# Attention on eight cores: transposes and products ahead of the scores in each round, and a psum bank moved from the scores to the transposes

## The chip, the cores and the metric

One Trainium2 chip, all 8 cores, each running the same program on its own data. Core c takes batch c // 2 and the even or the odd rows of its 2048 tokens: it holds keys and values of all 2048 and computes 1024 output rows. The metric is the device time of the slowest core in microseconds (us).

## What is computed

A transformer layer: layer norm, causal attention with 16 heads of 128, output projection and residual; then layer norm, a router that picks 4 of 16 experts, the experts' gated feed-forward and a shared one, and residual. The part that matters here:

```python
q = jnp.einsum('btc,hcd->bhtd', x, Wq) + bq[None, :, None, :]
k = jnp.einsum('btc,hcd->bhtd', x, Wk) + bk[None, :, None, :]
v = jnp.einsum('btc,hcd->bhtd', x, Wv) + bv[None, :, None, :]
scores = jnp.einsum('bhtd,bhsd->bhts', q, k) * scale
probs = jax.nn.softmax(scores + causal, axis=-1)
y = jnp.einsum('bhts,bhsd->bhtd', probs, v)
```

## The kernel before

The stages run one after another: layer norm into ln1T (transposed, bf16), attention, output projection (L529), second layer norm and router, then 17 experts (L679, L707), each computed for all rows.

Attention loops over 16 heads, and in a head over 8 strips k of 128 query rows. Strip k sees 256 (k+1) keys. Its work is in four helpers:

- `s_front(k)`: for each chunk of up to 512 keys a matmul of q against k into a bank of psS (L368), a clamp at 90 on VectorE (L386; for the last 256 keys L381, which also adds the mask, with L376 for the rest of a last chunk of 512), and the exponential on ScalarE into psb with its row sum (L391). Chunks rotate over the four banks of psS. Strips 0 to 7 have 1, 1, 2, 2, 3, 3, 4 and 4 chunks.
- `s_back(k)`: sum and reciprocal on VectorE (L404, L407), and the scaling of the whole strip psb in place on ScalarE (L411).
- `pt_part(k)`: 2 (k+1) transposes of 128x128 on TensorE, up to eight in a group, into psPT (L424), and one copy for each group on ScalarE into ptb (L429). From k = 4 on there are two groups. psPT is one bank, so that the second group waits for the copy of the first.
- `pv_part(k, h)`: 2 (k+1) matmuls of v against ptb into psPV (L437), and for every fourth strip a copy to YT (L444).

In a round k of the loop the order is s_front(k), s_back(k-1), pt_part(k-2), pv_part(k-3). Behind strip 7 come s_back(7), the projections of the next head (`projall`: ten groups of 16 matmuls, L347, into two buffers psP, each evicted by ScalarE, L351), the weight loads for the head after (L470), and a tail: pt_part(6), pv_part(5), pt_part(7), pv_part(6), pv_part(7), and `vtrans`, two groups of eight transposes of v through psPT (L459) with copies into vsb (L463).

Each engine takes its queue in this written order. The class Sched puts waits in where a token, such as ("psPT", 0), was last written or read by another engine. psum has eight banks: psP 2, psS 4, psPT 1, psPV 1.

Of the kernel before, what the change touches and what calls it, by code (L numbers as in the profile page):

```python
# [7 lines left out]
F32 = mybir.dt.float32  # L8
BF16 = mybir.dt.bfloat16
# [142 lines left out]
def build_program():  # L152
    nc = bass.Bass("TRN2", target_bir_lowering=False)
# [23 lines left out]
    with ExitStack() as top:  # L177
# [11 lines left out]
        with ExitStack() as sAB:  # L189
# [3 lines left out]
            with ExitStack() as s1:  # L193
# [125 lines left out]
                with ExitStack() as at:  # L319
                    EA = at.enter_context  # L320
# [4 lines left out]
                    psb = [EA(nc.sbuf_tensor(f"psb{s}", [128, 2048], BF16)) for s in range(3)]  # L325
                    ptb = [EA(nc.sbuf_tensor(f"ptb{s}", [128, NCT, HD], BF16)) for s in range(2)]
                    psP = [EA(nc.psum_tensor(f"psP{j}", [128, 512], F32)) for j in range(2)]
                    psS = EA(nc.psum_tensor("psS", [128, 2048], F32))
                    psPT = [EA(nc.psum_tensor("psPT0", [128, 1024], BF16))] * 2
                    psPV = EA(nc.psum_tensor("psPV", [128, 512], F32))  # L330

                    lnr = ln1T[:].rearrange("p c (k w) -> p c k w", w=256)
                    rb = [0]
# [21 lines left out]
                    def s_front(k):  # L355
                        par = k % 2
                        pb = k % 3
                        base = 12 * par
                        L = 256 * (k + 1)
                        widths = [512] * (L // 512) + ([256] if L % 512 else [])  # L360
                        nchunks = len(widths)
                        off = 0
                        for ci, w in enumerate(widths):
                            bk = rb[0] % 4
                            rb[0] += 1
                            S.group("pe",
                                    [lambda e, bk=bk, w=w, off=off, k=k:
                                     e.matmul(psS[:, bk * 512:bk * 512 + w],  # L368
                                              qt[:, k * 128:(k + 1) * 128],
                                              kt[:, off:off + w], start=True, stop=True)],  # L370
                                    reads=[("qt", k // 4), ("kt", off // 512)], writes=[("psS", bk)])
                            if ci == nchunks - 1:
                                mo = bk * 512 + w - 256
                                if w == 512:
                                    S.op("dve", lambda e, bk=bk:
                                         e.tensor_scalar(psS[:, bk * 512:bk * 512 + 256],  # L376
                                                         psS[:, bk * 512:bk * 512 + 256],
                                                         90.0, None, ALU.min),
                                         reads=[("psS", bk)], writes=[("psS", bk)])
                                S.op("dve", lambda e, mo=mo:  # L380
                                     e.scalar_tensor_tensor(psS[:, mo:mo + 256], psS[:, mo:mo + 256],  # L381
                                                            90.0, mask_sb[:], ALU.min, ALU.add),
                                     reads=[("psS", bk), ("mask",)], writes=[("psS", bk)])
                            else:
                                S.op("dve", lambda e, bk=bk, w=w:
                                     e.tensor_scalar(psS[:, bk * 512:bk * 512 + w],  # L386
                                                     psS[:, bk * 512:bk * 512 + w],
                                                     90.0, None, ALU.min),
                                     reads=[("psS", bk)], writes=[("psS", bk)])
                            S.op("act", lambda e, bk=bk, w=w, off=off, base=base, ci=ci, pb=pb:  # L390
                                 e.activation(psb[pb][:, off:off + w], psS[:, bk * 512:bk * 512 + w], AF.Exp,  # L391
                                              bias=cst[:, 2:3], scale=1.0,
                                              accum_out=st_at[:, base + 5 + ci:base + 6 + ci]),
                                 reads=[("psS", bk), ("cst",)], writes=[("psb", pb), ("sum", par, ci)])
                            off += w
# [19 lines left out]
                    def pt_part(k):  # L415
                        pb = k % 3
                        tb = k % 2
                        nkc = 2 * (k + 1)
                        for ri, r in enumerate(range(0, nkc, 8)):
                            pt = psPT[ri % 2]  # L420
                            pttok = ("psPT", 0)
                            n = min(8, nkc - r)
                            fns = [lambda e, j=j, r=r, pb=pb, pt=pt:
                                   e.transpose(pt[:, (j - r) * 128:(j - r + 1) * 128],  # L424
                                               psb[pb][:, j * 128:(j + 1) * 128], ident[:])
                                   for j in range(r, r + n)]
                            S.group("pe", fns, reads=[("psb", pb), ("ident",)], writes=[pttok])
                            S.op("act", lambda e, r=r, n=n, tb=tb, pt=pt:
                                 e.copy(ptb[tb][:, r:r + n, :],  # L429
                                        pt[:, 0:n * 128].rearrange("p (a b) -> p a b", b=128)),  # L430
                                 reads=[pttok], writes=[("ptb", tb)])

                    def pv_part(k, h):
                        tb = k % 2
                        nkc = 2 * (k + 1)
                        fns = [lambda e, j=j, k=k, nkc=nkc, tb=tb:
                               e.matmul(psPV[:, (k % 4) * 128:(k % 4 + 1) * 128],  # L437
                                        vsb[:, j, :], ptb[tb][:, j, :],
                                        start=(j == 0), stop=(j == nkc - 1))
                               for j in range(nkc)]  # L440
                        S.group("pe", fns, reads=[("vsb",), ("ptb", tb)], writes=[("psPV",)])
                        if k % 4 == 3:
                            S.op("act", lambda e, h=h, k=k:
                                 e.copy(YT[:, h, (k - 3) * 128:(k + 1) * 128], psPV[:]),  # L444
                                 reads=[("psPV",)], writes=[("yt",)])
# [9 lines left out]
                    def vtrans(h):  # L455
                        for ri, r in enumerate(range(0, 16, 8)):
                            pt = psPT[ri % 2]
                            pttok = ("psPT", 0)
                            fns = [lambda e, j=j, r=r, pt=pt: e.transpose(pt[:, (j - r) * 128:(j - r + 1) * 128],  # L459
                                                                          vtt[:, j * 128:(j + 1) * 128], ident[:])  # L460
                                   for j in range(r, r + 8)]
                            S.group("pe", fns, reads=vtt_toks + [("ident",)], writes=[pttok])
                            S.op("act", lambda e, r=r, pt=pt: e.copy(vsb[:, r:r + 8, :],  # L463
                                                                     pt[:].rearrange("p (a b) -> p a b", b=128)),
                                 reads=[pttok], writes=[("vsb",)])
# [7 lines left out]

                    projall(0)
                    vtrans(0)
                    prefetch(1)
                    for h in range(NH):
                        for k in range(NST):
                            s_front(k)
                            if k >= 1:  # L480
                                s_back(k - 1)
                            if k >= 2:
                                pt_part(k - 2)
                            if k >= 3:
                                pv_part(k - 3, h)
                        s_back(7)
                        if h + 1 < NH:
                            projall(h + 1)
                            if h + 2 < NH:
                                prefetch(h + 2)  # L490
                        pt_part(6)
                        pv_part(5, h)
                        pt_part(7)
                        pv_part(6, h)
                        pv_part(7, h)
                        if h + 1 < NH:
                            vtrans(h + 1)
# [331 lines left out]
```

## Time and profile before

| | us |
|---|---|
| median of the runs (2) | 5053.6 |
| lowest, highest | 5014.83, 5092.37 |
| the profiled execution's own time | 4576.85 |
| its span on the slowest core (core 1) | 4575.2 |
| spans of the eight cores | 4567.7 to 4575.2 |
| granted TensorE clock, mean of a core | 0.921 to 0.925 |

Over the span TensorE (PE) is busy 3933.2 us (86%), VectorE (DVE) 948.7, ScalarE (ACT) 962.6, GpSimd (POOL) 88.0. PEld is the loading of weights into TensorE, beside the matmuls. Lines are those of the kernel before. The eight cores do the same, so one is read. A row of the timeline gives start, duration, engine, line, operation, and in brackets how long the engine sat idle before it and who released it; several instructions in a row are merged (x8).

### The profile page before, as it was taken

To read this page: it belongs to the slowest core of one execution; us is meant where nothing else is said; L and a number is where in the kernel's file an instruction comes from. 1 tells how busy PE (TensorE), PEld (TensorE's weight loads), DVE (VectorE), ACT (ScalarE), POOL (GpSimd) and SP (SyncE) were. 2 spreads that over 40 slices of the span, in tenths; PEclk is the share of its full clock that TensorE was granted. 3 is DMA by queue.
4 is the path that set the end of the run, shared out by engine and by line. 5 is a ranking of instruction groups with operands and counts; after the bars stand their busy time and mean duration, and the time that the engine had idled before them with its cause. 6 is when DMAs were issued, how large, how long until landed. Compare 5 with 4: busy or idle time off the path is not lost.

```text
span 4575.2 us, 50217 instructions; the slowest of 8 cores (4567.7 to 4575.2 us)
## 1 busy us (share of the span) xinstructions
PE 3933.2 (86%) x19553; PEld 1868.9 (41%) x19553; DVE 948.7 (21%) x1709; ACT 962.6 (21%) x1555; POOL 88.0 (2%) x129
## 2 busy tenths in 40 slices
PE   2767667677675729999999999999999999999999
PEld 2333334333333314444444444444444444444444
DVE  5121111211111131221221211212212212112122
ACT  3464554545543030000000000000000000000000
POOL 0000000000000000000000000000000000000000
PEclk9878778787786959999999999999999999999999
DMA  6201101011005420652552562462463363264261
GB/s 198 65 15 24 19 15 28 15 23 20 15 14 78 72 37 6 105 86 40 96 95 40 87 106 42 74 111 43 69 111 52 60 111 61 50 111 73 38 111 74
DMA packets 74100, 284.41 MB, mean 62 GB/s; under 512 B 2960, under 2 KB 11408, under 8 KB 69776
## 3 DMA queue, kind: packets, MB, share of 16 engines
q0 software_dynamic: 68832, 247.61, 32.6%
q1 hardware_dynamic: 5040, 33.58, 2.2%
q8 instruction: 165, 2.70, 0.2%
q14 instruction: 63, 0.52, 0.0%
HBM read 520.39 MB, written 8.39 MB: 116 GB/s over the span
## 4 chain that ended last, share of the span: by engine, by line
PE 62%; DVE 1%; ACT 1%; DMA 1%; issue 0%; POOL 0%; DVEq 0%; ACTq 0%; POOLq 0%
PE psD L707 21%; PE psG L679 21%; PE psU L679 21%; DMA ebr_sb<-ebr 1%; DVE g_sb L694 1%; ACT lnb L649 0%; PE psL L654 0%; ACT L637 0%; DVE X2T L659 0%; DVE bnr L626 0%; DVE bnr L632 0%; DVE bnr L630 0%; DVE bnr L628 0%; ACT st_ln L637 0%; ACT st_ln L640 0%
## 5 line engine op out<-in xcount | busy, mean ns | idle before, releaser
L707 PE MATMUL psD<-wd_b,g_sb 128*128 128x512 bf16 x4352 | 944.7, 379 | 35.8 <-DVE g_sb L694 35.8
L679 PE MATMUL psG<-X2T,wg_b 128*128 128x512 bf16 x4352 | 946.0, 379 | 0.0
L679 PE MATMUL psU<-X2T,wu_b 128*128 128x512 bf16 x4352 | 944.9, 379 | 0.0
L690 ACT ACTIVATE g_sb<-psG,cst 128x512 bf16<-128x512 f32 x272 | 186.9, 687 | 2611.9 <-PE psG L679 2611.8
L707 PEld LDWEIGHTS psD<-wd_b,g_sb 128*128 128x128 bf16 x4352 | 423.4, 98 | 557.2 <-issue 51.6
L679 PEld LDWEIGHTS psG<-X2T,wg_b 128*128 128x128 bf16 x4352 | 426.0, 98 | 514.2 <-issue 1.6
L679 PEld LDWEIGHTS psU<-X2T,wu_b 128*128 128x128 bf16 x4352 | 425.9, 98 | 513.4
L694 DVE TENSOR_TENSOR g_sb<-psU,g_sb 128x512 bf16<-128x512 f32 x272 | 188.2, 692 | 1681.5 <-PE psU L679 1681.5
L721 DVE SCALAR_TENSOR_TENSOR x_res<-psD,c_all,x_res 128x512 f32<-128x512 f32 x512 | 384.4, 751 | 540.4 <-PE psD L707 540.4
L424 PE MATMUL psPT<-ident,psb 128*128 128x128 bf16 x1152 | 128.9, 267 | 349.9 <-ACT ptb L429 309.8
L424 PEld LDWEIGHTS psPT<-ident,psb 128*128 128x128 bf16 x1152 | 92.8, 118 | 424.3 <-issue 420.6
L381 DVE SCALAR_TENSOR_TENSOR psS<-psS,mask_sb 128x256 f32<-128x256 f32 x128 | 54.9, 429 | 830.0 <-PE psS L368 822.6
L347 PE MATMUL psP<-ln1T,wvb 128*128 128x512 bf16 x1024 | 223.6, 379 | 0.0
L347 PE MATMUL psP<-ln1T,wkb 128*128 128x512 bf16 x1024 | 223.6, 379 | 0.0
L391 ACT ACTIVATE psb<-psS,cst 128x512 bf16<-128x512 f32 (+1 forms) x320 | 206.9, 647 | 40.8 <-DVE psS L386 10.4
L411 ACT ACTIVATE psb<-psb,cst,st_at 128x256 bf16<-128x256 bf16 (+7 forms) x128 | 171.1, 1336 | 0.0
L429 ACT COPY ptb<-psPT 128x1024 bf16<-128x1024 bf16 (+1 forms) x192 | 151.9, 791 | 74.7 <-PE psPT L424 74.7
L386 DVE TENSOR_SCALAR psS<-psS 128x512 f32<-128x512 f32 x192 | 124.8, 695 | 202.0 <-PE psS L368 201.8
L529 PE MATMUL psW<-wo_b,YT 128*128 128x512 bf16 x512 | 119.1, 387 | 42.4 <-DMA wo_b<-wo 42.4
L347 PEld LDWEIGHTS psP<-ln1T,wkb 128*128 128x128 bf16 x1024 | 100.1, 98 | 121.2
L347 PEld LDWEIGHTS psP<-ln1T,wvb 128*128 128x128 bf16 x1024 | 100.2, 98 | 120.8
L347 PE MATMUL psP<-ln1T,wqb 128*128 128x512 bf16 x512 | 135.8, 428 | 1.7 <-PEq L124 1.7
(95 smaller groups left out, 1275.3 us busy)
## 6 DMA issues: line engine op xcount, KB each, us to landing
wg_b<-wgt POOLq DMA_DIRECT2D x16, 4096.0 KB, 28.1
wu_b<-wut POOLq DMA_DIRECT2D x16, 4096.0 KB, 27.9
wd_b<-wdt POOLq DMA_DIRECT2D x32, 2048.0 KB, 22.6
xsl<-xkv SPq DMA_DIRECT2D x16, 1024.0 KB, 5.9
wqb<-wq POOLq DMA_DIRECT2D x16, 512.0 KB, 5.1
wkb<-wk POOLq DMA_DIRECT2D x16, 512.0 KB, 5.1
wvb<-wv POOLq DMA_DIRECT2D x16, 512.0 KB, 5.1
x_res<-xkv SPq DMA_DIRECT2D x8, 1024.0 KB, 19.0
```

The costliest lines, as they stand in the source:

```text
L347: e.matmul(p[:], w[:, ct, :], rhs, start=(ct == 0), stop=(ct == NCT - 1)))
L386: e.tensor_scalar(psS[:, bk * 512:bk * 512 + w], psS[:, bk * 512:bk * 512 + w], 90.0, None, ALU.min),
L391: e.activation(psb[pb][:, off:off + w], psS[:, bk * 512:bk * 512 + w], AF.Exp, bias=cst[:, 2:3], scale=1.0, accum_out=st_at[:, base + 5 + ...
L411: e.activation(psb[pb][:, 0:L], psb[pb][:, 0:L], AF.Identity, bias=cst[:, 1:2], scale=st_at[:, base + 10:base + 11]),
L424: e.transpose(pt[:, (j - r) * 128:(j - r + 1) * 128], psb[pb][:, j * 128:(j + 1) * 128], ident[:])
L429: e.copy(ptb[tb][:, r:r + n, :], pt[:, 0:n * 128].rearrange("p (a b) -> p a b", b=128)),
L529: fns = [lambda e, m=m, ct=ct, sl=sl: e.matmul(psW[m][:], YT[:, ct, m * 128:(m + 1) * 128], wo_b[sl][:, ct, :], start=(ct == 0), stop=Fals ...
L679: e.matmul(p[:], w[:, ct, mi * 128:(mi + 1) * 128], X2T[:, ct, th * 512:(th + 1) * 512], start=(ct == 0), stop=(ct == NCT - 1))
L690: S.op("act", lambda e, p=p, mi=mi: e.activation(g_sb[:, mi, :], p[:], AF.Silu, bias=cst[:, 1:2], scale=1.0), reads=[ptok, ("cst",)], writ ...
L694: S.op("dve", lambda e, p=p, mi=mi: e.tensor_tensor(g_sb[:, mi, :], p[:], g_sb[:, mi, :], ALU.mult), reads=[ptok, ("gsb", mi)], writes=[(" ...
L707: e.matmul(p[:], g_sb[:, ic, mtl * 128:(mtl + 1) * 128], wd_b[:, ic, co * 512:(co + 1) * 512], start=(ic == 0), stop=(ic == 7))
L721: e.scalar_tensor_tensor(x_res[:, mt, co * 512:(co + 1) * 512], p[:], c_all[:, mt, e_i:e_i + 1], x_res[:, mt, co * 512:(co + 1) * 512], AL ...
```

## The change

Three things, all in attention. psS loses a bank and its chunks rotate over three. psPT gets a second bank, and the two groups of `pt_part` and of `vtrans` alternate between them with tokens of their own. In the loop over strips pt_part(k-2) and pv_part(k-3) are moved ahead of s_front(k) and s_back(k-1). The tail is written as before.

```diff
-                    psS = EA(nc.psum_tensor("psS", [128, 2048], F32))
-                    psPT = [EA(nc.psum_tensor("psPT0", [128, 1024], BF16))] * 2
+                    psS = EA(nc.psum_tensor("psS", [128, 1536], F32))
+                    psPT = [EA(nc.psum_tensor(f"psPT{j}", [128, 1024], BF16)) for j in range(2)]
@@ s_front
-                            bk = rb[0] % 4
+                            bk = rb[0] % 3
@@ pt_part, and the same in vtrans
                             pt = psPT[ri % 2]
-                            pttok = ("psPT", 0)
+                            pttok = ("psPT", ri % 2)
@@ the loop over strips
                         for k in range(NST):
-                            s_front(k)
-                            if k >= 1:
-                                s_back(k - 1)
                             if k >= 2:
                                 pt_part(k - 2)
                             if k >= 3:
                                 pv_part(k - 3, h)
+                            s_front(k)
+                            if k >= 1:
+                                s_back(k - 1)
                         s_back(7)
```

## Rows read from the trace of the kernel before

**Rows 1.** Busy time by stretch: attention, experts, one head's softmax, projections, tail.

```profile
core 1: us, PE busy (x) PEld busy (x) DVE busy (x) ACT busy (x) POOL busy (x), PEclk, DMA share, GB/s
149.00:1427.00 1278.00, 897.24 (x5280) 484.16 (x5280) 226.88 (x640) 679.62 (x1175) 22.80 (x44) 0.79 0.11 18
...
1700.00:4575.00 2875.00, 2826.97 (x13088) 1277.30 (x13088) 603.21 (x844) 194.84 (x281) 52.02 (x64) 1.00 0.43 74
...
806.10:839.90 33.80, 15.81 (x96) 9.47 (x94) 14.18 (x40) 28.93 (x58) 0.00 (x0) 0.52 0.00 1
839.90:875.60 35.70, 35.70 (x164) 15.82 (x162) 0.00 (x0) 8.01 (x10) 1.06 (x2) 0.98 0.18 30
875.60:888.50 12.90, 8.03 (x90) 7.12 (x89) 0.00 (x0) 5.91 (x7) 0.53 (x1) 0.74 0.25 42
```

**Rows 2.** TensorE's waits, whole execution: us, times, longest.

```profile
PE psPT L424 <- ACT ptb L429: 309.8, 143, 5.7
```

**Rows 3.** Timeline, TensorE, softmax of one head.

```profile
809.42 0.37 PE L424 MATMUL psPT<-ident,psb 128*128 128x128 bf16 x2 [2.48 <-ACT psb L411]
...
818.96 1.01 PE L424 MATMUL psPT<-ident,psb 128*128 128x128 bf16 x8 [1.63 <-ACT ptb L429]
819.77 0.85 PE L437 MATMUL psPV<-ptb,vsb 128*128 128x128 bf16 x6
820.41 1.70 PE L368 MATMUL psS<-kt,qt 128*128 128x512 bf16 x4
...
830.46 1.91 PE L368 MATMUL psS<-kt,qt 128*128 128x512 bf16 x4
...
839.92 8.21 PE L347 MATMUL psP<-ln1T,wqb 128*128 128x512 bf16 x32
```

**Rows 4.** Timeline, VectorE, strip 7 of that head.

```profile
831.20 1.90 DVE L386 TENSOR_SCALAR psS<-psS 128x512 f32<-128x512 f32 x3 [7.50 <-PE psS L368]
833.01 0.42 DVE L376 TENSOR_SCALAR psS<-psS 128x256 f32<-128x256 f32 x1
833.53 0.43 DVE L381 SCALAR_TENSOR_TENSOR psS<-psS,mask_sb 128x256 f32<-128x256 f32 x1
```

**Rows 5.** Timeline, ScalarE, the same head's softmax.

```profile
808.59 0.59 ACT L411 ACTIVATE psb<-psb,cst,st_at 128x256 bf16<-128x256 bf16 x1
809.12 0.69 ACT L391 ACTIVATE psb<-psS,cst 128x512 bf16<-128x512 f32 x1
...
826.63 1.65 ACT L411 ACTIVATE psb<-psb,cst,st_at 128x1536 bf16<-128x1536 bf16 x1
...
832.00 0.69 ACT L391 ACTIVATE psb<-psS,cst 128x512 bf16<-128x512 f32 x1 [0.65 <-DVE psS L386]
832.59 0.19 ACT L391 ACTIVATION_READ_ACCUMULATOR psb<-psS,cst 128x1 f32 x1
...
835.46 1.87 ACT L411 ACTIVATE psb<-psb,cst,st_at 128x1792 bf16<-128x1792 bf16 x1
...
839.63 2.10 ACT L411 ACTIVATE psb<-psb,cst,st_at 128x2048 bf16<-128x2048 bf16 x1
844.62 0.69 ACT L351 ACTIVATE qt<-psP,bqt_s 128x512 bf16<-128x512 f32 x1 [2.89 <-PE psP L347]
```

**Rows 6.** Timeline, TensorE, the same head's tail.

```profile
877.70 0.49 PE L424 MATMUL psPT<-ident,psb 128*128 128x128 bf16 x6 [1.50 <-ACT ptb L429]
...
879.34 1.01 PE L424 MATMUL psPT<-ident,psb 128*128 128x128 bf16 x8 [0.48 <-ACT ptb L429]
881.71 1.01 PE L424 MATMUL psPT<-ident,psb 128*128 128x128 bf16 x8 [1.35 <-ACT ptb L429]
882.52 3.68 PE L437 MATMUL psPV<-ptb,vsb 128*128 128x128 bf16 x30
...
888.04 0.61 PE L459 MATMUL psPT<-ident,vtt 128*128 128x128 bf16 x8 [1.40 <-ACT vsb L463]
```

**Rows 7.** Timeline, all engines, the last head's end and the output projection's start.

```profile
1409.02 1.87 ACT L411 ACTIVATE psb<-psb,cst,st_at 128x1792 bf16<-128x1792 bf16 x1
...
1425.36 0.59 ACT L444 CAST YT<-psPV 128x512 bf16<-128x512 f32 x1 [2.50 <-PE psPV L437]
...
1449.82 5.00 PE L529 MATMUL psW<-wo_b,YT 128*128 128x512 bf16 x16 [24.55 <-DMA wo_b<-wo]
```

## What I expect, and how it is worked out

> **What bounds the kernel now.** I read the busy time by stretch first. The attention part, 149 to 1427 us, is 1278 us of the execution, and the experts behind it, 2875 us, have TensorE busy for 2827 us [rows 1]; the change does not touch them, so only attention is at stake. One head there is about 82 us and has three stretches [rows 1]: the softmax (806.1 to 839.9), where ScalarE is busy 28.93 of 33.8 us and TensorE works at 0.52 of its clock; the projections of the next head (to 875.6), where TensorE is busy all the time; and a tail (to 888.5), where neither is full. The longest waits of TensorE say which buffer is short: 309.8 us in 143 waits are transposes into psPT held up by ScalarE's copies out of it [rows 2]. But a TensorE wait costs only where ScalarE idles too. In the softmax the rows of ScalarE follow one another nearly without a gap [rows 5], so there TensorE's waiting is cover, not loss. In the tail both wait in turns.
>
> Names: X is the start of the first exponential of strip 7; F(k) the scores and exponentials of strip k, B(k) its scaling pass on ScalarE, P(k) transposes and copies, V(k) the product with v.
>
> **What the order does.** Before, ScalarE's queue in one round holds exp(k), B(k-1), copies P(k-2). P(k-2) needs a scaling one round old, so TensorE transposes while ScalarE is busy with exp(k) and B(k-1). After, the queue holds exp(k), B(k-1), and then, in the next round, copies P(k-1), which need the scaling just finished. Behind them in TensorE's queue stand V(k-2) and the scores F(k+1), behind those VectorE's clamp, and behind that exp(k+1). So at each of six boundaries (strips 2 to 7) ScalarE ends a scaling and the whole chain is in the open. Its pieces:
> - scaling end to first transpose: B(0) ends at 808.59+0.59 = 809.18, the transpose starts at 809.42: 0.24 us [rows 3, 5].
> - transposes: eight take 0.81 us until V starts, 0.10 each; V: six take 0.64, 0.107 each [rows 3].
> - scores to clamp: 830.46 to 831.20, 0.74; the clamp 0.70, and ScalarE 0.10 later at 832.00 [rows 3 to 5].
>
> The six boundaries hold 2+4+6+8+10+12 = 42 transposes (4.2 us) and 0+2+4+6+8+10 = 30 products (3.2), and six times 0.24+0.74+0.70+0.10 = 1.78 (10.7): 18.1 us per head. The second bank is already used here: the second group of P(4) and P(5) goes without waiting for a copy, and the copies (1.0 us at most each) lie beside V and the scores. Before, the same distances, from the end of the scaling of strip k-2 to exp(k), are -0.06 at strip 2 (809.12 against 809.18) and 3.72 at strip 7 (832.00 against 826.63+1.65); the four between, read in the same way, are 0.16, 0.36, 0.59 and 0.79 [rows 5] (the first and the last of the six stand there). Sum 5.6. **X comes 12.5 us later in each head.**
>
> **What it gives back ahead of the projections.** Before, these stand behind P(5) and V(4), which wait in the queue for copies that lie behind exp(7) and B(6): they start at 839.92, 7.92 us after X = 832.00 [rows 3, 5]. After, only the scores of strip 7 stand ahead. Here the third psS bank counts: chunk 3 needs chunk 0's bank, free at X+0.78 (832.59+0.19), then 0.24 for the handover and 0.43 for the matmul (the four scores take 1.91 with their fill): the projections start at X+1.45. That is **6.5 us earlier against X**. ScalarE then still has a backlog to X+7.3 (B(6) starts at X+3.46, 1.77 on, then B(7) 2.10), 5.9 us behind the projections' start; the first q group asks for it 4.7 us after that start (844.62 against 839.92), and its buffer is wanted again only at 8.2 us (32 matmuls in 8.21) [rows 3, 5]. The eviction ends at about 6.6. So 1.6 us of cover remain, and the backlog is priced at nothing; without the cover it costs what it exceeds. The same psS bank inside a strip: chunk 3's clamp pair, 0.42 and 0.43 with a start-to-start of 0.52 [rows 4], ends by X+0.78+0.24+0.74+0.52+0.43+0.10 = X+2.8, which is when its exponential is due (three of 0.92): nothing.
>
> **The tail.** Four waits of TensorE, 1.50+0.48+1.35+1.40 = 4.73 us, are for the one psPT buffer [rows 6]. With two, the groups of one tile follow each other; only the first group of P(7) still waits some 0.3 for the first copy of P(6). That gives 4.4 us. V(6) and V(7) run at 3.68 us for 30, 0.12 each, the lower level (1.2 GHz); without the pauses the clock, 0.98 in the projections just before [rows 1], may stay at 2.4 GHz for V(6), up to 1.2 us more before V(7) has to wait for copies. I take half: **5.0 us less**.
>
> Here the Trainium skill bears on the change. Perfetto Trace Analysis, section Matmuls, says that independent matmul groups should rotate through PSUM banks, so that one group's evacuation overlaps the next group's matmuls. By the rule the 309.8 us of waiting would be open to gain; by the rows only the tail's four waits a head are, since the others lie beside a busy ScalarE.
>
> **Sum.** Per head +12.5-6.5-5.0 = +1.0 us, fifteen heads: +15. The last head has no projections: before, from X to the end of its last copy are 1425.36+0.59-(1409.02-3.46) = 20.4 us [rows 7]. After, B(7) ends at X+7.3, its P(6) copies end at 8.2 and 8.9, P(7) is transposed from 8.5 and copied until 11.5, V(7) takes 0.25+1.8, the copy 0.7: X+14.3, 6.1 less. So +12.5-6.1 = +6.4. The first v transposes, ahead of head 0, give 0.9 (no second wait). In all **+20 us**. The output projection starts behind a weight load that waits for attention's end (24.55 us idle [rows 7]), so nothing behind takes it up. On the profiled execution's own 4576.9 us this is 4597 (+0.4%). The median of the runs shown, 5053.6, is 477 us above that execution, and the two runs lie 39 us to either side of it; no row says where that time is. I add the 20 us there: **5074 us**.
>
> **Bounds.** The tail's clock: 9 us either way (0.6 in 15 heads). The start of the projections at the lower level: 32 matmuls in 8.21 us are 1.3 above the 0.215 each of the rest (27.5 us for 128) [rows 1, 3]; if this surcharge doubles, +20. Below: none of it. With the runs' scatter of 39 the forecast's own range is 5026 to 5142.
>
> **Rivals.**
> - *Faster: the exposure is hidden after all.* If ScalarE found other work at the boundaries, 12.5 us a head go away: 15 x -11.5, -6.1 and -0.9 are -180 us, 4874. This is where the rotation rule of the Trainium skill (the same section) would lead. For it: the 309.8 us. Against: ScalarE takes its queue in order in every row, and nothing stands between B(k-1) and copies P(k-1). Chance 0.05.
> - *The clock stays up in the softmax.* TensorE's part of the exposure (4.2+3.2, and 0.3 of each score) halves: 5.5 us a head, 88 in sixteen, in all -68: 4986, still no change by 2%. Against: 0.52 there now, and TensorE gets more pauses. Chance 0.08.
> - *Slower: each boundary costs more than the rows of an overlapped chain show*, since five handovers now come one behind another with empty queues. Each us more at the 96 boundaries is 96 us: at one us, 5170. It decides from 0.84 us a boundary on (101 us less the 20). For it: no row shows this chain in the open. Against: the tail's waits do show three of the handovers, 0.1 to 0.25 us each. Chance 0.15.
> - *The forecast*, 0.72.
>
> A measurement of this kernel can tell about 2% from no change, 101 us. Faster 0.05, same 0.72+0.08 = 0.80, slower 0.15. The range leaves out the first and third rival and takes in the second: 4985 to 5145.
>
> **What would show it.** In the profile after: ScalarE's waits for psPT (L429) and for the clamp (L386) at every strip of every head, in the softmax about 12 us more idle; TensorE's wait for the scaling (L411) in place of the wait for the copies (L429), at all strips instead of one a head; projections starting about 1.5 us after X; v transposed about 5 us sooner after the projections' end; head period near 83 us. Wrong if the period falls below 80 or rises above 88, or if the first q eviction delays the third projection group.

## The result, and the profile after

| | before | after |
|---|---|---|
| median of all runs, us | 4749.7 (18 runs) | 4596.1 (19 runs) |
| the profiled execution's own time | 4576.85 | 4594.69 |
| spans of the eight cores | 4567.7 to 4575.2 | 4572.6 to 4593.1 |
| start of attention's last copy (L444), mean of eight cores | 1422.0 | 1436.7 |
| one head, mean of 15 heads and 8 cores | 81.87 | 82.51 |

The ratio is 1.0031, interval 1.0021 to 1.0042: 14 us slower, no change by the bound of 2%. The medians can't be compared as they stand, since in some executions of either kernel the cores of one die or both have a lower granted clock and the time is up to 700 us longer; the ratio is that of the others, and so is each one below.

A head is taken from the first scaling of one head to that of the next (L411 at 256 columns). The stretches of one head after, on core 1 (busy us and count of each engine, PEclk the granted clock): the softmax from the first exponential to X, the projections, and the tail up to the next head's first exponential.

```profile
core 1: us, PE busy (x) PEld busy (x) DVE busy (x) ACT busy (x) POOL busy (x), PEclk, DMA share, GB/s
813.20:850.10 36.90, 15.05 (x89) 9.15 (x89) 10.75 (x30) 23.96 (x49) 0.00 (x0) 0.54 0.00 0
851.30:886.10 34.80, 34.80 (x161) 15.60 (x161) 1.41 (x6) 11.86 (x17) 1.06 (x2) 1.00 0.18 31
886.10:895.10 9.00, 5.96 (x92) 5.06 (x89) 1.20 (x3) 6.82 (x9) 0.53 (x1) 1.00 0.36 60
```

These stretches are not cut where those of [rows 1] are: there the softmax runs on to the projections' start, and the tail ends at the next head's first scores. In the kernel before, the stretch from the first exponential to X of the head in [rows 1] reads:

```profile
807.30:832.00 24.70, 12.31 (x66) 6.90 (x67) 11.01 (x31) 21.49 (x47) 0.00 (x0) 0.50 0.00 1
```

ScalarE was busy there for 21.5 of 24.7 us and is now for 24.0 of 36.9: its idle time went from 3.2 to 12.9 us. The tail, up to the next first exponential, went from 14.05 us to 8.92. TensorE's longest wait in attention (us, times, longest), which answers to [rows 2]:

```profile
PE psPT L424 <- ACT psb L411: 359.4, 97, 4.6
```

and those of ScalarE:

```profile
ACT ptb L429 <- PE psPT L424: 109.3, 97, 1.5
ACT psb L391 <- DVE psS L386: 73.5, 96, 1.0
```

The wait for the copies (309.8 us) is nearly gone (12.3 us are left), and one for the scaling stands in its place. ScalarE's two waits come 96 or 97 times: six strips in sixteen heads. In before, the whole execution shows 74.7 and 10.4 us for the same two.

ScalarE's timeline at strips 5 and 7 of one head (start, duration, line, and the idle time before), against [rows 5]:

```profile
829.02 1.23 ACT L411 ACTIVATE psb<-psb,cst,st_at 128x1024 bf16<-128x1024 bf16 x1
831.60 1.01 ACT L429 COPY ptb<-psPT 128x1024 bf16<-128x1024 bf16 x1 [1.35 <-PE psPT L424]
833.48 0.69 ACT L391 ACTIVATE psb<-psS,cst 128x512 bf16<-128x512 f32 x1 [0.87 <-DVE psS L386]
...
844.34 1.65 ACT L411 ACTIVATE psb<-psb,cst,st_at 128x1536 bf16<-128x1536 bf16 x1
847.35 1.74 ACT L429 COPY ptb<-psPT 128x1024 bf16<-128x1024 bf16 x2 [1.35 <-PE psPT L424]
850.08 0.69 ACT L391 ACTIVATE psb<-psS,cst 128x512 bf16<-128x512 f32 x1 [0.99 <-DVE psS L386]
...
853.01 0.69 ACT L391 ACTIVATE psb<-psS,cst 128x512 bf16<-128x512 f32 x1 [0.30 <-DVE st_at L404]
...
853.69 3.85 ACT L411 ACTIVATE psb<-psb,cst,st_at 128x1792 bf16<-128x1792 bf16 x2
857.45 0.67 ACT L351 ACTIVATE qt<-psP,bqt_s 128x512 bf16<-128x512 f32 x1
```

and TensorE's of the same head, against [rows 3, 6]:

```profile
830.50 1.01 PE L424 MATMUL psPT<-ident,psb 128*128 128x128 bf16 x8 [4.06 <-ACT psb L411]
831.30 0.84 PE L437 MATMUL psPV<-ptb,vsb 128*128 128x128 bf16 x6
831.94 1.49 PE L368 MATMUL psS<-kt,qt 128*128 128x512 bf16 x3
...
846.25 1.44 PE L424 MATMUL psPT<-ident,psb 128*128 128x128 bf16 x12 [3.75 <-ACT psb L411]
847.48 1.27 PE L437 MATMUL psPV<-ptb,vsb 128*128 128x128 bf16 x10
848.55 1.41 PE L368 MATMUL psS<-kt,qt 128*128 128x512 bf16 x3
851.11 0.38 PE L368 MATMUL psS<-kt,qt 128*128 128x512 bf16 x1 [1.16 <-ACT psb L391]
851.33 7.39 PE L347 MATMUL psP<-ln1T,wqb 128*128 128x512 bf16 x32
...
886.18 0.94 PE L424 MATMUL psPT<-ident,psb 128*128 128x128 bf16 x14
...
888.28 0.61 PE L424 MATMUL psPT<-ident,psb 128*128 128x128 bf16 x8 [0.49 <-ACT ptb L429]
889.22 0.61 PE L424 MATMUL psPT<-ident,psb 128*128 128x128 bf16 x8 [0.33 <-ACT ptb L429]
...
892.29 1.06 PE L459 MATMUL psPT<-ident,vtt 128*128 128x128 bf16 x16
```

At strip 5 one reads the chain in the open: the scaling ends at 830.25, transposes from 830.50, copy from 831.60, scores from 831.94, exponential at 833.48; 3.23 us, in which ScalarE works for 1.01. At strip 7 the twelve transposes run without a wait between the groups, the fourth score waits for its bank (1.16), and the projections start at 851.33, 1.25 us after X = 850.08. The 16 transposes of v are one piece.

### The profile page after: what moved, and what is told of

It reads as the page before. It is cut to its first block, busy times and chain, and to the rows that moved or that the text cites. A ratio compares the mean times of both kernels' runs of the same rounds, so it can differ in the third digit from the quotient of the medians.

```text
span 4593.1 us, 50108 instructions; the slowest of 8 cores (4572.6 to 4593.1 us)
## 1 busy us (share of the span) xinstructions
PE 3912.6 (85%) x19553; PEld 1853.7 (40%) x19553; DVE 953.6 (21%) x1709; ACT 975.2 (21%) x1555; POOL 88.0 (2%) x129
## 4 chain that ended last, share of the span: by engine, by line
PE 62%; DVE 1%; ACT 1%; DMA 1%; issue 0%; POOL 0%; DVEq 0%; ACTq 0%; POOLq 0%
PE psD L707 21%; PE psG L679 20%; PE psU L679 20%; DMA ebr_sb<-ebr 1%; DVE g_sb L694 1%; ACT lnb L649 0%; PE psL L654 0%; ACT L637 0%; DVE X2T L659 0%; DVE bnr L626 0%; DVE bnr L632 0%; DVE bnr L630 0%; DVE bnr L628 0%; ACT st_ln L637 0%; ACT st_ln L640 0%
## 5 line engine op out<-in xcount | busy, mean ns | idle before, releaser
L411 ACT ACTIVATE psb<-psb,cst,st_at 128x256 bf16<-128x256 bf16 (+7 forms) x128 | 169.5, 1336 | 0.0
L368 PE MATMUL psS<-kt,qt 128*128 128x512 bf16 (+1 forms) x320 | 137.7, 540 | 37.2 <-ACT psb L391 36.0
```

The costliest lines, as they stand in the source:

```text
L368: e.matmul(psS[:, bk * 512:bk * 512 + w], qt[:, k * 128:(k + 1) * 128], kt[:, off:off + w], start=True, stop=True)],
L411: e.activation(psb[pb][:, 0:L], psb[pb][:, 0:L], AF.Identity, bias=cst[:, 1:2], scale=st_at[:, base + 10:base + 11]),
```

## The experiments

The kernels are called by their first two letters where that is plain. The question is whether a small result is the sum of large terms with different signs or of small ones. So the parts are run apart. A head (mean of 15 heads and the cores of one execution) is given beside each ratio, since it is read from the trace and does not hang on the rest of the kernel.

| kernel | order of the round | psS / psPT banks | head, us | ratio to before |
|---|---|---|---|---|
| before | old | 4 / 1 | 81.87 | 1 |
| after | new | 3 / 2 | 82.51 | 1.0031 (1.0021 to 1.0042) |
| e1_banks_only | old | 3 / 2 | 71.59 | 0.9652 (0.9631 to 0.9674) |
| e2_order_only | new | 4 / 1 | 88.84 | 1.0248 (1.0218 to 1.0278) |
| e3_score_bank_only | old | 3 / 1 | 81.91 | 1.0009 (0.9997 to 1.0022) |
| e4_start_held | new, projections behind P(6), V(5) | 3 / 2 | 88.73 | 1.0237 (1.0207 to 1.0267) |
| e5_order_to_strip4 | new to strip 4 | 3 / 2 | 76.88 | 0.984 (from 2 runs) |
| e6_v_in_softmax | old, v projections at strips 4 to 7 | 3 / 2 | 61.44 | 0.9316 (0.9298 to 0.9335) |
| e7_tail_bank_only | old | 3 / 2, second in the tail only | 78.43 | 0.9908 (0.9858 to 0.9958) |
| e8_order_at_strip7 | new at strip 7 | 3 / 2 | 71.7 | see there |

The same heads can be cut into four stretches: from the first scaling to X, from X to the projections' start, the projections, and from their end to the next first scaling (us, means over the 15 heads and the cores):

| kernel | to X | to the projections | projections | tail |
|---|---|---|---|---|
| before | 23.42 | 7.93 | 36.14 | 14.39 |
| after | 35.89 | 1.28 | 35.37 | 9.97 |
| e1_banks_only | 21.63 | 3.76 | 36.23 | 9.97 |
| e2_order_only | 39.03 | 0.16 | 35.93 | 13.71 |
| e4_start_held | 36.01 | 8.49 | 36.22 | 8.00 |
| e5_order_to_strip4 | 27.46 | 3.79 | 35.67 | 9.97 |
| e7_tail_bank_only | 23.54 | 8.00 | 36.93 | 9.97 |
| e8_order_at_strip7 (six cores) | 24.83 | 1.34 | 35.59 | 9.97 |

### The banks without the order

```diff
 # against the changed kernel
                         for k in range(NST):
+                            s_front(k)
+                            if k >= 1:
+                                s_back(k - 1)
                             if k >= 2:
                                 pt_part(k - 2)
                             if k >= 3:
                                 pv_part(k - 3, h)
-                            s_front(k)
-                            if k >= 1:
-                                s_back(k - 1)
```

> The old order of the round (scores first) with the new banks: three for psS, two for psPT. Theory S (the result is a sum of three terms, read from the two traces: exposure +12.2 us a head, earlier projections -6.7 to -7.5, tail -5.1): no exposure here. At strip 7 the second group of P(4) no longer waits, so that X comes 2.0 us sooner; P(5) and V(4) need no copy made in the meantime, so that projections start at about X+3.8 instead of X+7.9; the tail gives 5.1. That is -11.3 us a head, about -175 in all: 4405 us against 4580, ratio 0.962. Theory N (TensorE's waits for psPT are covered wherever ScalarE is busy, only the tail counts): -5 a head, -80 in all, 4500, ratio 0.983. If neither bank matters: 4580.

Measured: 4420.7 us, ratio 0.9652, a head of 71.59 us; 10.3 us a head less than before (11.3 expected). X comes 1.8 us sooner (2.0 expected), the projections 4.2 sooner against X (4.1), and the tail gives 4.4 where 5.1 stood: most of the miss is the tail. Theory N is out. ScalarE's timeline at strips 6 and 7:

```profile
809.75 1.66 ACT L411 ACTIVATE psb<-psb,cst,st_at 128x1536 bf16<-128x1536 bf16 x1
811.30 1.51 ACT L429 COPY ptb<-psPT 128x1024 bf16<-128x1024 bf16 x2
812.71 0.59 ACT L444 CAST YT<-psPV 128x512 bf16<-128x512 f32 x1
813.19 0.70 ACT L391 ACTIVATE psb<-psS,cst 128x512 bf16<-128x512 f32 x1
```

and TensorE's behind it:

```profile
814.24 0.58 PE L368 MATMUL psS<-kt,qt 128*128 128x512 bf16 x1 [3.13 <-ACT psb L391]
814.62 1.48 PE L424 MATMUL psPT<-ident,psb 128*128 128x128 bf16 x12
815.89 1.27 PE L437 MATMUL psPV<-ptb,vsb 128*128 128x128 bf16 x10
816.96 8.73 PE L347 MATMUL psP<-ln1T,wqb 128*128 128x512 bf16 x32
```

From the end of the scaling to X are 1.78 us (3.72 before), filled by both copies and the copy to YT without a gap, and the projections start at X+3.77 (7.92 before). ScalarE's queue is full in the softmax, and TensorE's work stands beside it.

### The order without the banks

```diff
 # against the kernel before
                         for k in range(NST):
-                            s_front(k)
-                            if k >= 1:
-                                s_back(k - 1)
                             if k >= 2:
                                 pt_part(k - 2)
                             if k >= 3:
                                 pv_part(k - 3, h)
+                            s_front(k)
+                            if k >= 1:
+                                s_back(k - 1)
```

> The new order of the round with the old banks: four for psS, one for psPT. Theory S: the exposure of 12.2 us a head stays, and at strips 6 and 7 the second group of transposes waits for the copy of the first in the open, 1.5 us each; projections start at about X+0.6, 7.3 sooner; the tail gives nothing. About +7 a head and +12 in the last, +120 in all: 4700 us, ratio 1.026. Rival (order and banks each move little, as the small difference of the pair suggests): within 20 us of 4580.

Measured: ratio 1.0248, a head of 88.84 us, +7.0 (7 expected). TensorE's timeline at strip 7 shows both parts of it:

```profile
809.14 1.01 PE L424 MATMUL psPT<-ident,psb 128*128 128x128 bf16 x8 [4.98 <-ACT psb L411]
811.50 0.59 PE L424 MATMUL psPT<-ident,psb 128*128 128x128 bf16 x4 [1.35 <-ACT ptb L429]
...
814.66 7.54 PE L347 MATMUL psP<-ln1T,wqb 128*128 128x512 bf16 x32
822.73 13.97 PE L347 MATMUL psP<-ln1T,wkb 128*128 128x512 bf16 x64 [0.53 <-ACT qt L351]
```

The second group waits 1.35 us for the copy, now with ScalarE idle around it. With four score banks the projections start still earlier, at X+0.18 in this head, and here the cover of ScalarE's backlog is used up: the third projection group waits 0.53 us for the first q eviction (11 times on this core, 6.5 us in all), the wait that the forecast had excluded by 1.6 us for the changed kernel.

### The score bank alone

```diff
 # against the kernel before
-                    psS = EA(nc.psum_tensor("psS", [128, 2048], F32))
+                    psS = EA(nc.psum_tensor("psS", [128, 1536], F32))
-                            bk = rb[0] % 4
+                            bk = rb[0] % 3
```

> Only the bank that psS loses: three score banks, one psPT, old order. Theory S: the fourth chunk of strip 7 is ready when its exponential is due; 0 to +5 us in all, ratio 1.000 to 1.001. Rival (the lost score bank is what costs in the changed kernel, not the order): at least the 12 us a head that X moved, +100 us or more, ratio 1.02 and above.

Measured: ratio 1.0009, a head of 81.91 against 81.87 us. The lost bank costs nothing that can be told from none.

### The early start of the projections taken back

```diff
 # against the changed kernel
                         s_back(7)
+                        pt_part(6)
+                        pv_part(5, h)
                         if h + 1 < NH:
                             projall(h + 1)
                             if h + 2 < NH:
                                 prefetch(h + 2)
-                        pt_part(6)
-                        pv_part(5, h)
                         pt_part(7)
```

> The changed kernel with P(6) and V(5) put ahead of the next head's projections, so that these wait for the scaling of strip 6 again. Theory S: projections start at about X+8.3 instead of X+1.3, and the tail behind them is 1.9 us shorter; +5 us a head, +77 in all against the changed kernel: about 4670 us, ratio to before 1.020. Rival (ScalarE's backlog sets the projections' end anyway, so that their early start is worth nothing): 4594 or less, ratio 1.003.

Measured: ratio 1.0237, a head of 88.73 us, 6.2 more than the changed kernel (5 expected). The projections wait for the scaling of strip 6 and come behind 14 transposes and 12 products:

```profile
816.61 1.65 PE L424 MATMUL psPT<-ident,psb 128*128 128x128 bf16 x14 [3.97 <-ACT psb L411]
818.06 1.49 PE L437 MATMUL psPV<-ptb,vsb 128*128 128x128 bf16 x12
819.34 8.72 PE L347 MATMUL psP<-ln1T,wqb 128*128 128x512 bf16 x32
```

So the early start is on the path. The 1.2 us above the expectation are largely the projections themselves, 0.86 us longer in the mean. The head shown has them in the first 32 matmuls: 8.72 us here, 7.39 in the changed kernel.

### The new order at some strips only

```diff
 # e5, against e1
-                            s_front(k)
-                            if k >= 1:
-                                s_back(k - 1)
+                            if k >= 5:
+                                s_front(k)
+                                s_back(k - 1)
                             if k >= 2:
                                 pt_part(k - 2)
                             if k >= 3:
                                 pv_part(k - 3, h)
+                            if k < 5:
+                                s_front(k)
+                                if k >= 1:
+                                    s_back(k - 1)
```

> The new banks, with the new order of the round only up to strip 4 and the old order from strip 5 on. Theory S: only the boundaries of strips 2, 3 and 4 are in the open; in the two traces their distances from scaling end to exponential are 1.69+2.38+2.80 = 6.9 us with the new order and 0.04+0.16+0.37 = 0.6 us with the old; 6.3 us a head, +101 us on e1_banks_only, ratio to before 0.987. Rival (the cost of the order comes from what it does at the late strips, four chunks on three score banks and two groups of transposes, or from its interplay with the projections): ratio as e1_banks_only, 0.965 to 0.970.

Measured: 4502.7 and 4510.4 us, against 4577 to 4582 of before: 0.984. A head is 76.88 us, 5.3 above e1_banks_only where 6.3 were expected. The rival is out. The timeline of ScalarE at the change of order shows the larger part of the difference:

```profile
856.20 1.23 ACT L411 ACTIVATE psb<-psb,cst,st_at 128x1024 bf16<-128x1024 bf16 x1
857.33 0.68 ACT L391 ACTIVATE psb<-psS,cst 128x512 bf16<-128x512 f32 x1
```

At strip 5 the exponential follows the scaling at once (-0.10 us); in e1_banks_only a copy lies between (0.58). That is 0.7 us: the copy now lies in the open chain of strip 4, where ScalarE waits anyway, and I had left out that the switch takes it out of this place. The projections are 0.56 us shorter as well, which I had not expected either. The three open distances came to 7.1 us (6.9 expected).

```diff
 # e8, against e1: at strip 7, P(5) and V(4) ahead of the scores
-                            s_front(k)
-                            if k >= 1:
-                                s_back(k - 1)
+                            if k < 7:
+                                s_front(k)
+                                if k >= 1:
+                                    s_back(k - 1)
                             if k >= 2:
                                 pt_part(k - 2)
                             if k >= 3:
                                 pv_part(k - 3, h)
+                            if k == 7:
+                                s_front(k)
+                                s_back(k - 1)
```

> e1_banks_only with the new order of the round at strip 7 only: P(5) and V(4) ahead of the scores of strip 7. Theory S: P(5) has waited for the scaling of strip 5 already beside the copies of P(4), so that 3.4 us of chain are added ahead of X, while projections start at X+1.3 instead of X+3.8: +0.9 us a head, +15 in all on e1_banks_only, ratio 0.9685. Rival (the early start of the projections is a gain of its own that only needs the move at strip 7): below e1_banks_only by 2 us a head, ratio 0.958.

For this kernel there is no ratio for the whole chip, and single cores are read instead: six show heads of 71.65 to 71.76 us against 71.59 in e1_banks_only, and on the first die cores took 4403.7 to 4416.5 us in three executions, where the kernel before took 4557.2 to 4576.5 there; the cores of e1_banks_only took 4401.7 to 4414.7. Both readings say: as e1_banks_only. Neither expectation held. The early start is no gain of its own: the chain costs 3.2 us ahead of X (3.4 expected), the projections start 2.4 us sooner against X (2.5 expected), and they are 0.64 us shorter, which I had not counted. Together +0.1 us a head.

### The second bank in the tail alone

```diff
 # against e1, in pt_part
-                            pt = psPT[ri % 2]
-                            pttok = ("psPT", ri % 2)
+                            rb2 = ri % 2 if k >= 6 else 0
+                            pt = psPT[rb2]
+                            pttok = ("psPT", rb2)
```

> e1_banks_only (old order, new banks), but inside the loop over strips the transposes use only the first psPT bank; strips 6 and 7 in the tail and the transposes of v alternate. Theory S: this leaves the tail's term alone, which over the heads of the trace of before is 14.3-9.95 = 4.3 us (from the projections' end to the first scaling of the next head), since the head read for the prediction had one of the longer tails. -4.3 us a head, -3 in the last, about -70 in all: 4510 us, ratio 0.985; a head of 77.5 us. The rest of what e1_banks_only gained (6 us a head) then belongs to the second group of transposes at strips 6 and 7 in the softmax and to the projections' start. Theory N (all of it is the tail): ratio 0.965, as e1_banks_only.

Measured: ratio 0.9908, with a wide interval that ends just short of the 0.985 expected; on the first die of that chip the profiled execution shows 4504.8 to 4514.5 us, where before took 4557.2 to 4576.5: some 60 us less, where 70 were expected. A head is 78.43 us, 3.4 less than before, where 4.3 were expected. The tail's gain is as expected, 10.0 us from the projections' end to the next scaling (14.4 before), but the projections take 36.9 us (36.1 before), 0.8 more, which was not expected. So a third of what e1_banks_only gained is the tail with these longer projections. The other 6.8 us are, by the stretches, 1.9 ahead of X and 4.2 at the projections' start, both from the second bank at strips 4 and 5, and 0.7 in the projections.

### A version from the findings: v projections in the softmax

In the softmax ScalarE is the bound and TensorE has room; in the projections it is the other way round. The four v groups of the next head are put behind the scores of strips 4 to 7; vtt is free there.

```diff
 # against e1
                             s_front(k)
+                            if k >= 4 and h + 1 < NH:
+                                ev = projv(h + 1, k - 4)
+                            else:
+                                ev = None
                             if k >= 1:
                                 s_back(k - 1)
+                            if ev:
+                                ev()
...
-                            projall(h + 1)
+                            projqk(h + 1)
```

`projv` issues one group of 16 matmuls into psP and returns its eviction to vtt; `projqk` is projall without the v part.

> e1_banks_only with the v projections of the next head taken out of the projections and put one group each behind the scores of strips 4 to 7; their evictions stand behind the scaling in ScalarE's queue. Theory S (in the softmax ScalarE is the bound and TensorE has room; in the projections TensorE is the bound): 13.8 us of matmuls leave the projections, 2.8 us of evictions come into the softmax, strip 7's transposes come about 1 us late; -10 us a head in 15 heads, -150 on e1_banks_only, about 4270 us, ratio to before 0.932. Rival (TensorE in the softmax is full at its lower clock, so that the work only moves): -40 us or less, ratio 0.956 and above.

Measured: 4266.7 us, ratio 0.9316, a head of 61.44 us, 10.2 less than e1_banks_only (10 expected). TensorE at strips 6 and 7:

```profile
779.04 3.61 PE L464 MATMUL psP<-ln1T,wvb 128*128 128x512 bf16 x16
782.49 0.72 PE L424 MATMUL psPT<-ident,psb 128*128 128x128 bf16 x10
783.05 0.61 PE L437 MATMUL psPV<-ptb,vsb 128*128 128x128 bf16 x8
783.50 0.81 PE L368 MATMUL psS<-kt,qt 128*128 128x512 bf16 x3
```

Ten transposes and eight products take 1.0 us here (782.49 to 783.50) and 1.9 us in e1_banks_only (807.70 to 809.62): with the v groups among them TensorE runs these pieces at 2.4 GHz instead of 1.2 (granted clock 0.89 from 762.0 to 791.4, where a softmax of before has 0.52). The rival, that TensorE is full in the softmax, fails for this reason too. How much of the 10.2 us is the clock's and how much the better overlap's is not separated.

## Why the prediction was near in its terms and wrong in its time

**The time.** 5074 us were forecast, in a range of 4985 to 5145, and the time is 4596.1. The step that failed is the last of the sum: "I add the 20 us there", to the median of the two runs, 5053.6. The 477 us between that median and the profiled execution were named and not explained. The runs showed in its place that the level of the kernel before is the profiled execution's: of its 18 runs, eight lie at 4575 to 4581 us, and the two, 5014.8 and 5092.4, are among the longer ones (where their 477 us come from stays open). The profiled execution had shown, with the experts' 2875 us at a granted clock of 1.00 [rows 1], that the kernel does run at 4577; at the least the range had to reach down to it. The same sum on that execution's time gave 4597, within 1 us of the measurement. That closeness is in part luck: the execution lies 3 us below the median of the eight, 4579.9, and the change was priced 6 us too high.

**The change: +20 us forecast, +14 measured.** The terms, for a head:

| term | forecast | one head read in each trace | mean of 15 heads and 8 cores |
|---|---|---|---|
| exposure at six boundaries, X later | +12.5 | +12.15 (first exponential to X: 24.70 and 36.85) | +12.31 |
| projections' start against X | -6.5 | -6.67 (7.92 and 1.25) | -6.65 |
| projections themselves | 0, bound +1.3 | -0.83 (35.68 and 34.85) | -0.77 |
| tail, to the next first exponential | -5.0 | -5.13 (14.05 and 8.92) | -4.25 |
| a head | +1.0 | -0.48 | +0.64 |
| last head | +6.4 | +5.6 | +6.0 |

Fifteen heads at +0.64, the last at +6.0 and the -0.9 us forecast for the first v transposes (taken as forecast, not measured) give +14.7, which is by how much attention's last copy comes later. That +0.64 is so near +1.0 is in part luck: the tail was priced 0.75 us too high and the projections were priced at nothing where they gave 0.77, and the two cancel.

- *The exposure.* The six distances from scaling end to exponential were built from a formula, 1.78 us plus 0.10 for a transpose and 0.107 for a product: 1.98, 2.39, 2.81, 3.22, 3.64, 4.05. The trace has 1.69, 2.38, 2.80, 3.23, 3.65, 4.09. The rows of a chain that was overlapped priced it in the open within 0.3 us at each boundary. e2 bears the term out: X comes 15.6 us later there, of which 3.0 are the two second groups that wait for a copy. e5 bears out its part at three strips.
- *The projections' start.* Right, and shown by e4. The forecast that the backlog of ScalarE is covered held: the first q eviction starts 6.1 us after the projections (5.9 forecast) and ends at 6.8 (6.6 forecast), and no group waits. But the cover was thinner than said: the third group starts at 858.55, 7.2 us on and not 8.2, so that 0.4 us were left and not 1.6. With a start 1.1 us earlier against X, e2 waits.
- *The lost score bank.* Priced at nothing; e3 has 1.0009. The chunk at strip 7 does come 0.15 us late (an idle of 0.30 before it), where "nothing" stood.
- *The clock in the projections.* I gave it a bound on the dear side only (+1.3), and it came out on the other side, at -0.77. See the last section.
- *The tail.* 4.4 us without the clock and up to 1.2 with it, of which I took half. Both parts were mis-sized. The head that I read had one of the longer tails (15.2 us from the projections' end to the next scaling; the 15 heads of this core run from 13.3 to 15.6, mean 14.3), and at a lower clock than the head after it:

```profile
875.80:890.70 14.90, 8.63 (x92) 7.20 (x89) 1.47 (x6) 7.83 (x11) 0.53 (x1) 0.77 0.21 36
957.90:971.00 13.10, 6.37 (x93) 5.13 (x89) 1.50 (x6) 7.86 (x11) 0.53 (x1) 1.00 0.24 41
```

  The second has the same four waits for psPT and takes 13.3 us with the clock at 1.00; the changed kernel takes 10.0, also at 1.00. So the banks alone give 3.3 us where 4.4 were forecast, and in the head read the clock gives the other 1.9; over the 15 heads it is 4.3. A sum that fits the two heads gives -0.48 and the mean +0.64, because one head had stood for fifteen.
- *The rivals.* "Faster, the exposure is hidden" would have been 4874 - 477 = 4397 on the right base; e1, where it is hidden by keeping the old order, took 4420.7. So the rotation of banks is worth 160 us, near the 180 of this rival though by other terms (X, the projections' start and the tail, as given with e1), and the order in the same change takes it all back. "Slower" needed 0.84 us more at a boundary; the six together took 0.3 us less than priced in the head read, 0.1 in the mean.

**The reading of the change.** The wait of 309.8 us was no measure of the gain: e1 removes most of it (69.6 us are left) and gains 160 us; the changed kernel removes it too, has another of 359.4 us and loses 14.

## What to carry to other kernels

In a pipeline over in-order queues, the place of an instruction sets how old its input is. Putting a stage right behind the one that makes its input puts its handovers between engines in the open; here that cost 12 us a head, which ate what a second psum bank gave. Price such a move by the chain's own rows, boundary by boundary, take the mean over the loop and not one round, and run the buffers and the order apart, since the better half may be worth keeping alone.

## What the runs showed of the hardware

The same 32 matmuls at the head of the projections do not always take the same time. Over the heads whose 160 matmuls are all on record, they take 7.39 us in 74 of 90 in after (9 us or more in 13), 8.06 to 8.77 in e1_banks_only, and 7.96 to 9.53 in before. The granted clock shows where the time goes. In the head of before read above (8.21 us [rows 3]), TensorE is idle for 5.3 us, works for 1.5 and then starts on them:

```profile
838.40:839.90 1.50, 1.43 (x14) 1.46 (x15) 0.00 (x0) 0.75 (x2) 0.00 (x0) 0.50 0.00 0
839.90:842.00 2.10, 2.10 (x9) 0.83 (x7) 0.00 (x0) 1.83 (x1) 0.00 (x0) 0.58 0.00 0
```

In the head of after (7.39 us), transposes, products and scores fill 3.90 of the 5.1 us ahead of them, and the clock is up before the first:

```profile
846.20:851.30 5.10, 3.90 (x26) 2.82 (x27) 1.90 (x3) 2.67 (x5) 0.00 (x0) 0.65 0.01 3
851.30:853.00 1.70, 1.70 (x9) 0.76 (x9) 0.93 (x3) 1.26 (x4) 0.00 (x0) 1.00 0.02 5
```

In that of e1_banks_only (8.73 us) 2.67 of 2.7 us are filled, behind 3.1 us of idleness, and the clock is still down:

```profile
814.20:816.90 2.70, 2.67 (x23) 2.49 (x24) 1.11 (x5) 2.40 (x7) 0.00 (x0) 0.50 0.00 0
816.90:819.00 2.10, 2.10 (x8) 0.79 (x6) 0.29 (x2) 2.10 (x2) 0.00 (x0) 0.50 0.02 4
```

But what stands right ahead does not settle it. In e5_order_to_strip4 the same transposes and products as in e1_banks_only stand ahead, behind 3.6 us of idleness. In one of its heads the clock is up from the first of the 32, which take 7.39 us, and in the head before it they take 8.50:

```profile
870.00:872.70 2.70, 2.70 (x23) 2.50 (x24) 1.15 (x5) 2.25 (x7) 0.00 (x0) 0.50 0.02 6
872.70:874.80 2.10, 2.10 (x13) 0.93 (x11) 0.26 (x2) 2.10 (x2) 0.00 (x0) 1.00 0.01 4
```

In e8 they take 7.39 us in 47 of 75 heads and 8.5 or more in the others, with one and the same order. So small work ahead of large matmuls can go with a clock that rises earlier, worth 0.64 us a head in e8; that the work causes it is likely, not shown. The Trainium skill, TensorE: Matmul & The Clock Gate, section What's actually happening, has the low clock as the default and says that activity releases it. The trace agrees: in the heads of before and of e1_banks_only the clock is 0.50 behind the idle stretch and 1.00 later in the row of matmuls.
